# The attention projection's third output tile in four column groups of 64 tokens, stored once and copied by the MLP's loads

**Profiler page.** One profiled execution on the slowest core, in us unless ns is written; L12 is line 12 of the kernel. 1 busy time (PEld: TensorE's weight loads), 2 busy tenths in 40 slices (PEclk: granted clock), 3 DMA queues, 4 the chain that ended last, 5 costly groups with the idle time before them and its releaser, 6 DMA issues.

```text
span 1341.7 us, 33549 instructions
## 1 busy us (share of the span) xinstructions
PE 1263.1 (94%) x11823; PEld 722.7 (54%) x11823; DVE 1031.7 (77%) x2358; ACT 886.6 (66%) x1760; POOL 304.3 (23%) x342
## 2 busy tenths in 40 slices
PE   7999858999999999999999999899999999999997
PEld 4788624555555555555555555444444444444443
DVE  4578657989999899998999999677666676666763
ACT  3468336877878778787787877755655656555562
POOL 3268311111122111122111221101212112121121
PEclk7679978999999999999999999999999999999999
DMA  8522112232232322323232221221121111211111
GB/s 179 132 69 61 38 46 65 61 115 84 91 102 72 115 82 91 98 75 115 72 101 92 81 98 48 100 66 45 44 86 46 44 43 43 74 55 43 43 44 36
DMA packets 71154, 100.45 MB, mean 75 GB/s; under 512 B 20272, under 2 KB 49104, under 8 KB 70992
## 3 DMA queue, kind: packets, MB, share of 16 engines
q1 hardware_dynamic: 70976, 97.57, 23.2%
q10 hardware_dynamic: 112, 1.99, 0.6%
HBM read 57.06 MB, written 23.07 MB: 60 GB/s over the span
## 4 chain that ended last, share of the span: by engine, by line
PE 82%; DVE 7%; issue 3%; DMA 3%; ACT 2%; SPq 1%; POOL 0%; ACTq 0%; DVEq 0%; POOLq 0%
PE scores L1826 16%; PE ring L1417 10%; PE ring L1470 9%; PE heads_out L1458 8%; PE scores L1839 7%; PE heads_out L1839 7%; PE ring L1430 5%; PE scores L1446 5%; PE scores L613 3%; PE ring L1852 2%; PE ring L1399 2%; PE ring L1387 2%; DMA space<-WT_in 1%; DVE x2s L1287 1%; PE ring L1863 1%
## 5 line engine op out<-in xcount | busy, mean ns | idle before, releaser
L968 ACT ACTIVATE pt<-scores 128x1024 f32<-128x1024 f32 x256 | 264.0, 1033 | 144.7 <-PE scores L1446 143.3
L1643 ACT ACTIVATE g<-scores,b1s 128x512 f32<-128x512 f32 x144 | 98.4, 686 | 124.2 <-PE scores L1826 123.7
L1417 PE MATMUL ring<-wh,hha 128*128 128x432 f16 x384 | 136.5, 356 | 33.7 <-DVE hha L1171 32.4
L1756 DVE CAST gh<-g 128x512 f16<-128x512 f32 x144 | 70.3, 488 | 115.3 <-ACT g L1643 114.9
L1826 PE MATMUL scores<-hh,wh 128*128 128x512 f16 x432 | 151.6, 381 | 2.7 <-DVE hh L1746 2.1
L1458 PE MATMUL heads_out<-pt,va 128*32 128x256 f32 x2048 | 137.0, 385 | 2.4 <-ACT OT L977 2.4
L1758 DVE TENSOR_TENSOR pt<-g,gh 128x512 f16<-128x512 f32 x144 | 115.9, 805 | 4.9
L1826 PE MATMUL scores<-hh,wl 128*128 128x512 f16 x288 | 109.8, 381 | 0.0
L1826 PE MATMUL scores<-hl,wh 128*128 128x512 f16 x288 | 109.8, 381 | 0.0
L1470 PE MATMUL ring<-oh,wh 128*128 128x256 f16 x384 | 105.6, 275 | 1.7 <-DVE ol L1277 1.6
L1470 PE MATMUL ring<-ol,wh 128*128 128x256 f16 x384 | 104.7, 273 | 0.0
(11 more groups left out here) (270 smaller groups left out, 3146.4 us busy)
## 6 DMA issues: line engine op xcount, KB each, us to landing
recs<-recs_d SPq DMA_DIRECT2D x128, 128.0 KB, 2.6
xs<-x_in SPq DMA_DIRECT2D x32, 384.0 KB, 3.2
x1k<-x SPq DMA_DIRECT2D x32, 384.0 KB, 2.9
x_d<-x2s SPq DMA_DIRECT2D x32, 384.0 KB, 2.4
y_out<-ys SPq DMA_DIRECT2D x32, 256.0 KB, 2.8
Gb<-G SPq DMA_DIRECT2D x64, 96.0 KB, 3.0
xp<-x_d SPq DMA_DIRECT2D x8, 768.0 KB, 4.8
pt<-x_d SPq DMA_DIRECT2D x8, 768.0 KB, 4.6
```

The lines of the kernel that those rows point to most:

```text
L968: nc.scalar.activation(pt[hp % 4][:].rearrange("p e k t -> p (e k t)"), SP[hp % 2][:].rearrange("p e n -> p (e n)"), ACT.Exp).then_inc(p_s ...
L1417: mm = nc.tensor.matmul(o[:, 0:432], x[p][:, k, 128 * t:128 * t + 128], w[:, k, c], start=(n == 0), stop=(n == 6))
L1643: nc.scalar.activation(g[j % 3][:], H1[j % 3][:], ACT.Gelu_apprx_tanh, bias=b1[:, j:j + 1], scale=1.0 / WS).then_inc(g_sb, 1)
L1756: nc.vector.tensor_copy(gh[:, j], g[j % 3][:]).then_inc(gh_sb, 1)
```

**Old kernel.**

| what | before |
|---|---|
| time, median of 3 runs (lowest, highest) | 1346.42 us (1345.1, 1347.82) |
| the profiled execution's own time; its span | 1343.43 us; 1341.7 us |
| TensorE busy (matmul) | 1263.1 us, 94% |
| VectorE, ScalarE, GpSimd busy | 1031.7 us (77%), 886.6 us (66%), 304.3 us (23%) |
| from 300 to 835 us (attention's rounds): TensorE, VectorE, ScalarE busy, of 535 us | 512.30, 489.70, 421.94 us |
| from 905 us on (the MLP), of 436 us: TensorE, VectorE, ScalarE busy | 427.96, 285.16, 247.14 us |
| granted TensorE clock in both stretches, as a share of full speed | 1.00 |
| load `recs<-recs_d`: issues, median from issue to landing | 128, 2.6 us |
| store `recs_d<-rsums`: issues, median from issue to landing | 32, 2.5 us |
| multiplication L1271 (`normalised`) waited for the load `recs<-recs_d` | 2.4 us in all, in 5 of 32 rounds |
| issue of one load of `xf` (L1535, 32 partitions), min/median/max | 315/419/663 ns |

**Reference program.**

```python
# layer 0: a rotation in a 64-dimensional subspace, one for each sequence
x = x + einsum('btd,nd->btn', z @ R - z, U)        # z = x @ U, R = expm(A(cond))
# layer 1: attention with 16 heads of 18 channels, then an MLP, both with gates from cond
h = rmsnorm(x) * (1 + scale_msa) + shift_msa
q, k, v = split(h @ qkv_w.T + qkv_b)               # q and k normalised per head
o = softmax(q @ k.T) @ v
x = x + tanh(gate_msa) * (o @ proj_w.T + proj_b)   # the projection
h2 = rmsnorm(x) * (1 + scale_mlp) + shift_mlp
y = x + tanh(gate_mlp) * (gelu(h2 @ fc1_w.T + fc1_b) @ fc2_w.T + fc2_b)
```

**Patch.** The third tile of the projection no longer computes the same 32 channels four times for 256 tokens. The 128 output partitions are four column groups of 32, and each computes the 32 channels for its own 64 tokens. The gate and the residual sum of this tile then take 64 elements of each partition. `x1k` gets the third tile of `x1` in the same layout, by four more copies. `x2` is stored by two DMAs, and the third tile's part goes into a tensor `x2r` of its own, once. The loads for the MLP read it four times, once for each place.

```diff
--- before.py
+++ after.py
@@ -786,7 +786,7 @@
         def sem(name):
             return sems.enter_context(nc.semaphore(name))
 
-        TH = T // 2
+        TH, TQ = T // 2, T // 4
         xs = [sb(f"xs{p}", [R, KT, T]) for p in range(2)]
         Gb = [sb(f"Gb{p}", [128, W]) for p in range(2)]
         zT = sb("zT", [128, TH])
...
@@ -878,7 +878,10 @@
                     return
                 p = m[1] % 2
                 sp.wait_ge(x1_sb, at(m, 2, 2))
-                sp.dma_start(x1k[p][:], x1[p][:]).then_inc(keep_in[p], 16)
+                sp.dma_start(x1k[p][:, 0:2], x1[p][:, 0:2]).then_inc(keep_in[p], 16)
+                for q in range(4):
+                    r = slice(REST * q, REST * q + REST)
+                    sp.dma_start(x1k[p][r, 2, 0:TQ], x1[p][r, 2, TQ * q:TQ * q + TQ]).then_inc(keep_in[p], 16)
 
             def take_sums(m):
                 if m is None:
...
@@ -906,15 +909,16 @@
                     return
                 p, s = m[1] % 2, bass.ds(number(m), 1)
                 sp.wait_ge(x2_sb, at(m, 3, 3))
-                sp.dma_start(dram["x2"][s].rearrange("o r k t -> (o r) k t"), x2s[p][:]).then_inc(x2_out[p], 16)
+                sp.dma_start(dram["x2"][s].rearrange("o r k t -> (o r) k t"), x2s[p][:, 0:2]).then_inc(x2_out[p], 16)
+                sp.dma_start(dram["x2r"][s].rearrange("o r (q t) -> o q r t", q=4), x2s[p][:, 2, 0:TQ]).then_inc(x2_out[p], 16)
 
             for p in range(2):
-                sp.sem_inc(x2_out[p], 16)
+                sp.sem_inc(x2_out[p], 32)
 
             def body(batch, centre):
                 if centre[0] is None and centre[1] == B - 1:
                     for p in range(2):
-                        sp.wait_ge(x2_out[p], 32)
+                        sp.wait_ge(x2_out[p], 64)
                     load_pair(sp, dram, (None, 0), keep["xp"], keep["xf"], pair_in)
                 load(batch(3))
                 take_sums(batch(-1))
...
@@ -1281,10 +1285,11 @@
                     return
                 q = m[1] % 2
                 if k == 0:
-                    dve.wait_ge(keep_in[q], uses(m, 16, 16))
-                    dve.wait_ge(x2_out[q], uses(m, 16, 16))
+                    dve.wait_ge(keep_in[q], uses(m, 80, 80))
+                    dve.wait_ge(x2_out[q], uses(m, 32, 32))
                 dve.wait_ge(pj_mm, at(m, 3, k + 1))
-                nc.vector.scalar_tensor_tensor(x2s[q][:, k], rb[f"pj{k}"][:, 0:T], vector(keep["gate"], m, 2 * GT, k), x1k[q][:, k],
+                t = T if k < 2 else TQ
+                nc.vector.scalar_tensor_tensor(x2s[q][:, k, 0:t], rb[f"pj{k}"][:, 0:t], vector(keep["gate"], m, 2 * GT, k), x1k[q][:, k, 0:t],
                                                ALU.mult, ALU.add).then_inc(x2_sb, 1)
 
             def body(batch, centre):
...
@@ -1467,7 +1472,12 @@
                 o, c = take(f"pj{k}", centre), slice(k * R, k * R + R)
                 terms = [(w, x, g) for g in range(4) for w, x in ((wph, oh), (wph, ol), (wpl, oh))]
                 for n, (w, x, g) in enumerate(terms):
-                    mm = nc.tensor.matmul(o[:, 0:T], w[:, g, c], x[:, g], start=(n == 0), stop=(n == 11))
+                    if k < 2:
+                        mm = nc.tensor.matmul(o[:, 0:T], w[:, g, c], x[:, g], start=(n == 0), stop=(n == 11))
+                    else:
+                        for q in range(4):
+                            mm = nc.tensor.matmul(o[REST * q:REST * q + REST, 0:TQ], w[:, g, 2 * R:2 * R + REST], x[:, g, TQ * q:TQ * q + TQ],
+                                                  start=(n == 0), stop=(n == 11), skip_group_check=True)
                 mm.then_inc(pj_mm, 1)
 
             def body(batch, centre):
...
@@ -1528,11 +1538,13 @@
 
 def load_pair(sp, dram, m, xp, xf, landed):
 
-    sp.dma_start(xp[:], dram["x2"][bass.ds(number(m) * 2, 2)].rearrange("b r k t -> r k b t")).then_inc(landed, 16)
+    sp.dma_start(xp[:, 0:2], dram["x2"][bass.ds(number(m) * 2, 2)].rearrange("b r k t -> r k b t")).then_inc(landed, 16)
+    for q in range(4):
+        sp.dma_start(xp[REST * q:REST * (q + 1), 2], dram["x2r"][bass.ds(number(m) * 2, 2)].rearrange("b r t -> r b t")).then_inc(landed, 16)
     QT = 2 * T // 4
     for q in range(4):
         b, rows = bass.ds(number(m) * 2 + q // 2, 1), slice(REST * q, REST * (q + 1))
-        sp.dma_start(xf[rows], dram["x2"][b, rows, 2, (q % 2) * QT:(q % 2 + 1) * QT].rearrange("b r t -> (b r) t")).then_inc(landed, 16)
+        sp.dma_start(xf[rows], dram["x2r"][b, :, (q % 2) * QT:(q % 2 + 1) * QT].rearrange("b r t -> (b r) t")).then_inc(landed, 16)
 
 
 def mlp(nc, io, dram, keep, out, sems):
...
@@ -1905,7 +1917,8 @@
     dram = {
         "A": nc.dram_tensor("skew_d", (B, D * D), F32, kind="Internal").ap(),
         "recs": nc.dram_tensor("recs_d", (4, 4 * T), F32, kind="Internal").ap(),
-        "x2": nc.dram_tensor("x2_d", (B, R, KT, T), F32, kind="Internal").ap(),
+        "x2": nc.dram_tensor("x2_d", (B, R, KT - 1, T), F32, kind="Internal").ap(),
+        "x2r": nc.dram_tensor("x2r_d", (B, REST, T), F32, kind="Internal").ap(),
     }
     with ExitStack() as ctx:
         def sb(name, shape, dt=F32):
...
```

More of the change, by code:

```diff
@@ L1121, in add_x @@
                 if th == 0:
-                    wait(dve, keep_in[p], uses(m, 16, 0))
+                    wait(dve, keep_in[p], uses(m, 80, 0))
                 dve.wait_ge(d_mm, at(m, 2, th + 1))
@@ L1591, in body @@
                     for p in range(2):
-                        sp.wait_ge(keep["x2_out"][p], 16 * NP + 16)
+                        sp.wait_ge(keep["x2_out"][p], 32 * NP + 32)
                 if fr is not None and not fixed(fr, 1):
@@ L1607, in head @@
                 for p in range(2):
-                    sp.wait_ge(keep["x2_out"][p], 48)
+                    sp.wait_ge(keep["x2_out"][p], 96)
                 load((None, 1))
@@ L1628, in body @@
                     wait(pool, y_out[p], uses(mid, 96, 0))
-                    pool.wait_ge(x_in[p], uses(mid, 80, 80))
+                    pool.wait_ge(x_in[p], uses(mid, 144, 144))
                     for k in range(2):
@@ L1646, in squares @@
             def squares(fr):
-                act.wait_ge(x_in[fr[1] % 2], uses(fr, 80, 80))
+                act.wait_ge(x_in[fr[1] % 2], uses(fr, 144, 144))
                 x = xp[fr[1] % 2].rearrange("r k b t -> r k (b t)")
@@ L1754, in halves @@
                     for p in range(2):
-                        dve.wait_ge(keep["keep_in"][p], 16 * NP)
+                        dve.wait_ge(keep["keep_in"][p], 80 * NP)
                 nc.vector.tensor_copy(gh[:, j], g[j % 3][:]).then_inc(gh_sb, 1)
```

**Effect.** The kernel now needs 4.7% more time.

The changed kernel takes 1407.99 us (median; 1405.91 to 1412.98) against 1345.76 us before in the same comparison: a ratio of 1.0466 (95% interval 1.0438 to 1.0495), 62 us slower. The forecast was 1378 us with a range up to 1396 us, so the direction was right and the size too small.

The account below looks back on a forecast made before the run. Attention's round of about 21 us was taken as set by TensorE and VectorE together; 1.1 us more for each of about 29 rounds, 32 us with the 0.2 us saving included, gave 1378 us, range 1354 to 1396 us.

Parts of the forecast that it names:

- TensorE is not alone in setting the round: In attention, TensorE saves up to 1 us of the third tile's 1.4 us, mostly lengthening its 0.58 us wait for `hha`.
- The shorter third `x2s` tile: On VectorE, shrinking this tile from 256 to 64 elements saves 0.2 us in each of 31 rounds, 6 us.
- The added issues delay the reciprocals by 1.9 us: In SyncE's queue, four small copies at 1.71 us and a second store at about 0.4 us delay the reciprocals' store.
- `normalised` has 0.3 us of slack: Spread loads land at 613.1, VectorE's `normalised` starts at 613.40; it slips about 1.6 us, costing 1.1 us a round.
- 0.5 us of idle time: Behind `normalised`, ScalarE's `oh` and exponentials slip too; idle time takes up a part, leaving 1.1 us a round.
- The MLP gains nothing: In the MLP after attention, no gain was claimed, since its loads are issued well ahead.
- The range of 1354 to 1396 us: Whole kernel: around 1378 us; chances 0.11 faster by over 0.2%, 0.05 within 0.2%, 0.84 slower by over 0.2%.

**Why the direction was right and the size wrong.**

The main cause, shown: the change puts five DMA issues, one more store of `x2` and four small copies of `x1`, into SyncE's queue ahead of the store of the softmax's reciprocals. That store starts 4.45 us behind the `x2` store in place of 1.05 us, and VectorE, ScalarE and TensorE all wait for what comes back from it. With the same five issues moved to where the queue is idle, the kernel took 1340.43 us; with only the four copies moved, 1351.80 us; with four copies (of 32 KB each, the bytes in all unchanged) split off the one copy of `x1` in the kernel before, 1385.79 us; the changed kernel took 1407.99 us and the one before 1345.76 us. (The moved copies read a constant tile instead of `x1`, so the values are not those of the changed kernel. Without the move, copies from that tile cost as much as those from `x1`, or more: 1422.74 us.)

Point by point:

- *TensorE is not alone in setting the round, and its saving falls ahead of its wait for `hha`, which VectorE delivers.* Right. With only the column groups and the short `x2s` tile put into the kernel before, that wait grew from 32.4 to 61.4 us over the 32 sequences, 0.9 us for each, and the round shrank by no more than VectorE's share.
- *The shorter third `x2s` tile gives 0.2 us a round, about 6 us.* Right: the round went from 21.08 to 20.87 us in that kernel, and the time fell by 4.6 us (to 1341.87 us), though its interval reaches no difference.
- *The added issues delay the reciprocals by 1.9 us, after 0.2 us won.* This is the step that failed, by its size. Four small copies were priced at 1.71 us, by four loads that bring the reciprocals from memory, and the second store at 0.4 us. The four copies from SBUF to SBUF took 2.49 us, about 0.62 us from one to the next, and the second store with its gap about 0.7 us. The delay against the `x2` store was 4.45 - 1.05 = 3.40 us, where 2.1 us were forecast. A nearer price was in the trace of before: SyncE's copy `sums<-OT`, also from SBUF to SBUF and of only 16 KB, takes 0.59 us to issue (median of 32).
- *`normalised` has 0.3 us of slack and slips by 1.6 us, and 1.1 us of that reach the round.* (`normalised` is VectorE's multiplication by the reciprocals.) Right in mechanism, too small in size. In one round of each kernel, `normalised` starts 10.20 us behind the `x2` store in place of 7.78 us, 2.42 us more. It is less than 3.40 us for two reasons. The store of the reciprocals was answered faster: the loads that read them back start 1.60 us behind it in place of 2.51 us, which the forecast did not have (1.93 us in the kernel with all five issues moved; why was not tried). And the slack was at most about 0.1 us, not 0.3: where `normalised` waited, it started 4.10 to 4.27 us behind the first of these loads in six rounds of five kernels (4.15 us in this round), and before it started 4.22 us behind it. From `normalised` to the next `x2` store it is 12.77 us in place of 13.30 us: 0.2 us of the `x2s` tile and 0.33 us of idle time taken up, where the forecast counted on 0.5 us of idle time. So 2.42 - 0.53 = 1.89 us a round in place of 1.1 us. The misses add up: 1.3 us more delay, 0.2 us less slack, 0.2 us less idle time, and 0.9 us back from the faster answer: 1.1 + 1.3 + 0.2 + 0.2 - 0.9 = 1.9 us. The average of the rounds is 1.95 us, and it is 61.9 us over all of them in place of 32 us.
- *The MLP gains nothing, its loads are issued well ahead.* Right: from the last `x2s` tile to the end it took 442.2 us before and 441.0 us after, with four more loads for each pair.
- *The range of 1354 to 1396 us.* The measured time lies 12 us above it. The range allowed for idle time to absorb more of the delay, and hardly for issues that cost more than the rows they were priced by.
- A wait that was not forecast, VectorE's write of the next `x1` for the copies of the old one (23.6 us in all), cost nothing beside the late reciprocals: with the small copies read from a constant tile, so that the write no longer waits for them, VectorE only waited longer for the reciprocals, 79.2 us in place of 52.9 us.

The Trainium skill, "DMA: Bandwidth & Descriptors", section "Issuing engines are not separate DMA queues", says that the time a sequencer needs to initiate a DMA is "usually small relative to the DMA itself". In the trace of the changed kernel an 8 KB copy took 0.59 us to issue, beside 1.8 us from issue to landing (medians). That is a third for one, but four issues of that length ahead of a store that others wait for added 39 us to the kernel before.

**What to carry to other kernels.**

Read the order of a DMA queue like that of an engine: what stands ahead of the store or load that another engine waits for can be on the path, however few bytes it moves. Price it by the issue time of a row of the same queue that is nearest in direction (memory to SBUF, SBUF to SBUF, or to memory) and in form. Where a layout change splits one transfer into several, count the issues by place and look for a stretch where the queue is idle; here the same five issues made the kernel 62 us slower or cost nothing. A saving of an engine that ends in a wait for another one only lengthens that wait, as TensorE's 0.9 us a round did here.

**What the runs showed of the hardware that was not expected.**

**The price of an issue does not follow the bytes.** Median issue times in the same queue, in the changed kernel: 0.59 us for a copy of 8 KB from SBUF to SBUF and 0.52 us for one of 256 KB; 0.38 us for a store of 256 KB and 0.66 us for the rearranged store of 32 KB; from memory, 0.36 us for the load of 384 KB (`xs`) and 0.57 us for one of 96 KB (`Gb`). One load of the reciprocals, over 32 partitions, took 0.42 us in the kernel before. The direction alone does not decide either; what does was not tried.

**VectorE and GpSimd hold each other up, and 20 to 40 ns decide which.** In the changed kernel with only the four small copies moved behind the loads of the next `x` (1351.80 us), rounds of 21.3 us and of 20.87 us follow each other irregularly. Two rounds of it, VectorE's `normalised` and then GpSimd's addition of the squares:

```profile
601.75 1.78 DVE L1282 TENSOR_TENSOR OT<-recs,OT 128x1024 f32<-128x1024 f32 x1 [0.20 <-DMA recs<-recs_d]
...
644.37 1.23 DVE L1282 TENSOR_TENSOR OT<-recs,OT 128x1024 f32<-128x1024 f32 x1
```

```profile
601.73 0.73 POOL L954 TENSOR_TENSOR sqa<-sqa,sq 128x256 f32<-128x256 f32 x1 [0.49 <-ACT sq L1006]
...
644.41 1.76 POOL L954 TENSOR_TENSOR sqa<-sqa,sq 128x256 f32<-128x256 f32 x1 [0.49 <-ACT sq L1006]
```

Where GpSimd starts first, at 601.73, it takes 0.73 us and `normalised` 1.78 us; where VectorE starts first, at 644.37, it takes 1.23 us and GpSimd 1.76 us. The delay falls on the path in the first case only, since TensorE, which reads the sum, waited for it only once in the 32 rounds. In the kernel before, VectorE was first (613.40 against 613.58) and GpSimd's addition took 1.63 us. In the changed kernel with the one copy of `x1` put back, where the second store delays the reciprocals a little, GpSimd was first (619.84 against 620.13), and `normalised` took 1.52 us behind a wait of 0.39 us. Its rounds are 21.31 to 21.41 us long; how much of the 0.5 us over 20.87 us is the wait and how much the slower row was not separated. The Trainium skill, "SBUF — State Buffer", section "SBUF: two separate sides", describes this as an exclusive lock on a port pair: of a VectorE operation with two SBUF inputs and a GpSimd one that reads SBUF, "whichever" starts first holds it for the whole instruction while the other waits. The rows agree but for 0.16 us: the second one started 0.71 and 1.19 us ahead of the first one's end and lost 0.55 and 1.03 us.

**TensorE's clock fell behind its longer waits.** The kernel in which the four small copies read a constant tile ahead of the reciprocals' store (1422.74 us) has rounds of about 24 us between those of 23 us. Two rounds of it, then the row of TensorE behind its wait in the second, and single microseconds there (columns: stretch, its length, busy us and instructions of PE, PEld, DVE, ACT, POOL, granted clock, DMA share, GB/s):

```profile
604.50:627.46 22.96, 19.44 (x256) 11.55 (x255) 19.00 (x45) 16.55 (x33) 3.15 (x4) 1.00 0.25 76
627.46:651.45 23.99, 20.93 (x256) 12.32 (x255) 18.58 (x45) 16.78 (x33) 3.05 (x4) 0.93 0.25 72
```

```profile
641.14 0.48 PE L1453 MATMUL scores<-qT,kT 64*128 64x256 f16 x4 [1.75 <-ACT pt L973]
```

```profile
640.50:641.50 1.00, 0.36 (x4) 0.11 (x4) 0.93 (x1) 1.00 (x2) 0.00 (x0) 0.90 0.00 0
641.50:642.50 1.00, 1.00 (x12) 0.95 (x12) 0.75 (x1) 1.00 (x5) 0.00 (x0) 0.50 0.00 0
```

TensorE had stood idle for 1.75 us up to 641.14, waiting for ScalarE. Its granted clock then went from 1.00 to 0.50 (2.4 to 1.2 GHz), and was back at full in the stretch from 645.5 us on. The round is 1.03 us longer than the one at full clock. In the first of the two rounds a wait of 1.63 us at the same place was not followed by a fall; why, was not tried. Nor does every fall cost time: the changed kernel has such rounds too, as that from 552.57 to 575.55 us, whose clock was 0.93 and fell behind the wait of 1.79 us for `hha`; it took 22.98 us, no more than its neighbours at full clock (23.25 and 22.91 us).
